# A two-layer decoder: the second layer's mask, recurrence, router and experts regrouped

### Which function is being tuned?

```python
# causal attention: 16 query heads of 128, 4 key/value groups
p = softmax(where(causal, q @ k.T, -1e30)); x = norm(x + (p @ v) @ w_dense)
# recurrence (mLSTM): 16 heads of 16, per batch and head, over 256 x 256 pairs
D = exp(log_D - max_log_D); C = (qh @ kh.T / 4) * D
h = (C / (max(|C.sum(-1)|, exp(-max_log_D)) + 1e-6)) @ vh
h = (h - mean_head) * rsqrt(var_head + 1e-6) * ln_scale; x = norm(x + h)
# router over E=64 masks: the 6 best of each token, regrouped in F=8 experts of K=8
scores = softmax(x @ gate_weight.T); w_dense = scores kept at the top 6
flat = w_dense[:, inv_mapping]          # (T, 8, 8)
scalar = flat.sum(-1); soft = softmax(where(flat == 0, -1e9, flat))
def fused(x, W, qa, qb, scale, w):      # a product and a mixture of 8 low-rank ones
    a = einsum('th,krh->tkr', x, qa); b = einsum('tkr,khr->tkh', a, qb)
    return x @ W.T + scale * einsum('tkh,tk->th', b, w)
def expert(...):                        # all 8 experts see every token, I=176
    xe = x + w @ mask_up_W.T
    return fused(silu(fused(xe, gate)) * fused(xe, up), down)
y = sum_f expert_f * scalar_f + shared_expert(x)   # shared: 352 wide
x = norm(x + y)
```

### What was edited?

Five parts, all in the second layer. Attention: the mask is added and the maximum taken in one VectorE instruction, and ScalarE then reads the scores from SBUF; the first four units are two heads of batch 0 and then of batch 1, begun when the first two token tiles are there. Recurrence: the products of two heads are issued together, each on its 64 rows of the array; the rings are two banks for exponents and four for products. Norm, router and shared expert: the head norm's last steps, the residual, the layer norm, the router and the shared expert run on halves of 512 tokens, partly inside the recurrence block; the six best are found by one `match_replace` in place of an index search and comparisons; the experts' first weights are loaded and cut there. Soft scores: they stand in three stacked copies of 32 rows (high, low, high) for four experts each, and the mask weights likewise (high, high, low), so that one product takes the place of three. Experts: the low-rank products of gate and up each use 64 rows side by side; the loop is unrolled; waits are per piece; one more product group is issued ahead; the sums of two token tiles share a bank.

```diff
+class MaskedAttend(Attend):
+
+
+    def scores(self, pe, n, b, q, key):
+        r = b % 2
+        at_least(pe, self.maxed, n - 1)
+        pe.matmul(self.score_ps[:, r, 0:P], q(0, P), key(0, P), start=True, stop=True)
+        pe.matmul(self.score_ps[:, r, P:P + S], q(P, S), key(0, S), start=True, stop=True).then_inc(self.scored, 1)
+
+    def maxima(self, dve, n, b):
+        r = b % 2
+        at_least(dve, self.turned, n - self.PROBS + 1)
+        dve.wait_ge(self.scored, n + 1)
+        for i, cells in enumerate((slice(0, P), slice(P, P + S))):
+            done = dve.tensor_tensor_reduce(self.probs[:, b, cells], self.score_ps[:, r, cells], self.k.mask_bf[:, cells],
+                                            -1.0, 3e38, ALU.add, ALU.min, self.nmax[:, b, i:i + 1])
+        done.then_inc(self.maxed, 1)
+
+    def exps(self, act, n, b):
+        act.wait_ge(self.maxed, n + 1)
+        act.activation(self.probs[:, b, 0:P], self.probs[:, b, 0:P], ACT.Exp, bias=self.nmax[:, b, 0:1], scale=-1.0,
+                       accum_out=self.total[:, b, 0:1])
+        act.activation(self.probs[:, b, P:P + S], self.probs[:, b, P:P + S], ACT.Exp, bias=self.nmax[:, b, 1:2],
+                       scale=-1.0, accum_out=self.total[:, b, 1:2]).then_inc(self.exped, 1)
...
+        EARLY = 4
+        first = [("x", 0), ("v", 0), ("x", 1), ("v", 1), ("kb", (0, 0)), ("qb", (0, 0)), ("qb", (1, 0)),
+                 ("x", 2)]
+        later = [("x", 4), ("v", 4), ("x", 5), ("v", 5), ("x", 6), ("v", 6), ("x", 7), ("v", 7),
+                 ("k", 4), ("k", 5), ("k", 6), ("k", 7)]
         beside = [[] for _ in range(UNITS)]
-        for u in range(UNITS):
+        beside[0] = [("v", 2), ("kb", (1, 0))]
+        beside[1] = [("x", 3), ("kb", (2, 0)), ("kb", (3, 0)), ("kb", (0, 1)), ("qb", (0, 1)), ("qb", (1, 1)), ("v", 3)]
...
-                    at_least(pe, C_done, n - RING + 1)
-                    b, h = divmod(n, LH)
-                    c, strip = h // 2, h % 2 * STRIP
-                    rows = slice(strip, strip + STRIP)
+                    at_least(pe, C_done, n + 2 - QK_RING)
+                    b, c = n // LH, n % LH // 2
                     for keys_at, x_at, to in ((b * S, slice(b * S, (b + 1) * S), slice(0, S)),
                                               (b * S + P, slice(b * S + P, (b + 1) * S), slice(S, CAUSAL))):
-                        last = pe.matmul(qk_ps[:, n % RING, to], k.key_stack[rows, c, keys_at:keys_at + P],
-                                         k.x_stack[rows, c, x_at], start=True, stop=True, tile_position=(strip, 0))
-                    last.then_inc(qk_done, 1)
+                        for i in range(2):
+                            rows = slice(i * STRIP, (i + 1) * STRIP)
+                            last = pe.matmul(qk_ps[:, (n + i) % QK_RING, to], k.key_stack[rows, c, keys_at:keys_at + P],
+                                             k.x_stack[rows, c, x_at], start=True, stop=True,
+                                             tile_position=(i * STRIP, 0))
+                    last.then_inc(qk_done, 2)
...
+                def mark(half):
+                    ts = tiles(half)
+                    dve.wait_ge(step, n[0])
+                    for t in range(HT * half, HT * (half + 1)):
+                        last = dve.match_replace(rest[:, t, :], top[:, t, :], scores[:, t, :], -1.0)
+                    chain(last)
+                    dve.wait_ge(cleared, 1)
+                    dve.scalar_tensor_tensor(dense[:, ts, 0:E1], left[:, ts, :], 0.0, expo[:, ts, :], ALU.is_lt, ALU.mult
+                                             ).then_inc(dense_done, 1)
...
+                pe.wait_ge(k.sh1_in, 16 * 3)
+                logits(0, (0, 1, 2, 3))
+                shared_up(0)
+                shared_up(1)
+                shared_up(2)
+                tokens.turn(pe, 4)
+                tokens.turn(pe, 5)
+                turn_dense(0)
+                map_dense(0)
+                shared_down(0)
+                tokens.turn(pe, 6)
+                tokens.turn(pe, 7)
+                logits(1, (4, 5, 6, 7))
+                shared_up(3)
+                turn_soft(0)
+                pe.wait_ge(down_read, 2)
+                shared_up(4)
+                turn_dense(1)
+                map_dense(1)
+                shared_up(5)
+                turn_soft(1)
+                shared_down(1)
 
...
+                for i in range(10):
+                    hn.do(dve, B - 1, i)
+                hn.do(dve, B - 2, 10)
+                hn.do(dve, B - 2, 11)
+                hn.residual(dve, 4)
+                hn.residual(dve, 5)
+                activate(0)
+                centre(0)
+                activate(1)
+                choose(0)
+                ln.apply(dve, 4)
+                ln.apply(dve, 5)
+                mark(0)
+                hn.do(dve, B - 1, 10)
+                hn.do(dve, B - 1, 11)
+                hn.residual(dve, 6)
+                hn.residual(dve, 7)
+                activate(2)
+                mask(0)
+                ln.apply(dve, 6)
+                ln.apply(dve, 7)
+                soften(0)
+                shared_sum(0)
+                centre(1)
+                choose(1)
+                mark(1)
+                activate(3)
+                soft_rest(0)
+                activate(4)
+                mask(1)
+                soften(1)
+                activate(5)
+                soft_rest(1)
+                shared_sum(1)
...
-        k.softT = Parts(m, "softT", [P, T])
+        k.softT = [m.sb(f"softT{i}", [3 * SIDE, T], F32R) for i in range(2)]
         k.scalar = m.sb("scalar", [P, NT, F1])
-        k.gate_w1 = m.sb("gate_w1", [P, DC, E1])
+        k.ew = ExpertWeights(m, k, I)
...
+                def low_inputs(n):
+
+                    e, half = divmod(n, 2)
...
+                    soft = k.softT[e // 4][:, half * HALF:(half + 1) * HALF]
                     for c in range(DC):
-                        product(pe, xe_ps[:, c, :], mu[:, r, c * P:(c + 1) * P], k.softT[:, tokens]
-                                ).then_inc(xe_proj, 1)
-                    pe.matmul(a_ps[:, :], rep[:, r, :], k.softT[:, tokens][1], start=True, stop=False)
-                    pe.matmul(a_ps[:, :], rep[:, r, :], k.softT[:, tokens][0], start=False, stop=True
+                        pe.matmul(xe_ps[:, c, :], mu[:, e % 2, c * P:(c + 1) * P], soft, start=True, stop=True
+                                  ).then_inc(xe_proj, 1)
+                    pe.matmul(a_ps[:, :], rep[:, e % 2, :], soft[0:2 * SIDE, :], start=True, stop=True
                               ).then_inc(wrep_proj, 1)
...
+                def gate_up_lora(n):
+                    if n % 2 == 0:
+                        pe.wait_ge(ew.lora_low, n // 2 + 1)
                     pe.wait_ge(aw_low, n + 1)
-                    for j in range(GU):
-                        last = product(pe, gu_ps[:, j, :], lora[:, i // 2, j * P:(j + 1) * P], aw_p[:, :], False, True)
+                    e = n // 2 % 2
+                    for left, right in ((lora.h, aw_p.l), (lora.h, aw_p.h), (lora.l, aw_p.h)):
+                        for j in range(2):
+                            rows = slice(j * KR, (j + 1) * KR)
+                            last = pe.matmul(gu_ps[:, j, :], left[rows, e, j * P:(j + 1) * P], right[rows, :],
+                                             start=False, stop=left is lora.l, tile_position=(j * KR, 0))
...
+                low_inputs(0)
+                factors(0)
+                gate_up(0, 0)
+                low_inputs(1)
+                gate_up(0, 1)
+                gate_up(0, 2)
+                for n in range(N):
+                    gate_up_lora(n)
+                    if n:
+                        down_out(n - 1)
+                    if n + 1 < N:
+                        factors(n + 1)
+                    down_input(n)
+                    if n + 1 < N:
+                        gate_up(n + 1, 0)
+                        if n + 2 < N:
+                            low_inputs(n + 2)
+                        gate_up(n + 1, 1)
+                        gate_up(n + 1, 2)
+                down_out(N - 1)
 
```

More of the change, by code:

```diff
@@ L1160, in of, with q_job @@
         def of(u):
+            if u < EARLY:
+                return u % 2, u % 2, u // 2
             return u // 2, u // 2 % H, u // (2 * H) * 2 + u % 2
+        def q_job(u):
+            step, head, b = of(u)
+            return number["qb", (head, b)] if u < EARLY else number["q", step]
         with nc.Block() as block:
@@ L1240, in job @@
                                              start=c == 0, stop=c == DC - 1)
+                    elif kind == "kb":
+                        g, b = which
+                        pe.wait_ge(k.xT_ready, xT_base + 2 * b + 2)
+                        for c in range(DC):
+                            last = pe.matmul(out[:, 0:S], k.w_kv[:, c, g * HD:(g + 1) * HD],
```

(46 more changed lines are left out.)

1077 lines of the change are left out of this document (610 added, 467 removed).

### What does the profiler show before the change?

The page is one execution under the profiler, slowest core; times in us unless marked ns, Lnnn a source line. Parts: engine busy times, 40 slices in busy tenths (PEclk is TensorE's granted clock), DMA queues, the critical chain, the costliest instruction groups (busy, mean ns, idle before and its releaser), DMA issues. The chain is left out here.

```text
span 1276.9 us, 19839 instructions
## 1 busy us (share of the span) xinstructions
PE 1094.6 (86%) x6152; PEld 878.5 (69%) x6152; DVE 723.5 (57%) x1861; ACT 554.3 (43%) x1526; POOL 473.8 (37%) x508
## 2 busy tenths in 40 slices
PE   4999999999937994789999998999268389999993
PEld 3888888888826993377788885555136277777773
DVE  6777777773653663266566412558544156666664
ACT  1455455552213551366676402667211244444442
POOL 5777777742574444441111001003500332222211
PEclk9999999999968997699999998779577699999997
DMA  9500000000016994150010100000010411111000
GB/s 322 209 20 19 24 25 25 25 1 1 26 57 192 357 339 133 56 177 24 22 59 25 34 1 19 6 1 2 0 41 1 148 50 50 50 50 49 1 1 33
DMA packets 83478, 85.34 MB, mean 67 GB/s; under 512 B 8545, under 2 KB 75943, under 8 KB 83280
## 3 DMA queue, kind: packets, MB, share of 16 engines
q1 hardware_dynamic: 76944, 67.00, 16.5%
q10 hardware_dynamic: 3392, 10.13, 2.0%
q0 software_dynamic: 3072, 7.34, 1.9%
HBM read 63.33 MB, written 22.02 MB: 67 GB/s over the span
## 5 line engine op out<-in xcount | busy, mean ns | idle before, releaser
L484 POOL TENSOR_TENSOR a_qk<-h,a_by_sin 128x512 f32<-128x512 f32 x64 | 88.8, 1388 | 5.0
L266 DVE TENSOR_REDUCE a_nmax<-a_score_ps 128x1 f32<-128x128 f32 x128 | 36.8, 288 | 87.0 <-PE a_score_ps L241 84.7
L290 ACT ACTIVATE a_probsT<-a_turn_ps 128x384 f32<-128x384 f32 x128 | 63.0, 492 | 44.1 <-PE a_turn_ps L249 44.1
L72 PE MATMUL a_proj_ps<-a_x_l,a_w_h 128*128 128x512 f32 x128 | 57.5, 450 | 17.3 <-POOL a_w_l L489 16.9
L1192 POOL TENSOR_TENSOR a_w_l<-a_w,a_w_h 128x256 fp32r<-128x256 f32 x32 | 23.3, 729 | 128.8 <-ACT a_w_h L1353 128.8
L2356 DVE TENSOR_TENSOR m_xe<-m_xe_ps,xT 128x512 f32<-128x512 f32 x32 | 21.9, 691 | 79.4 <-PE m_xe_ps L74 63.8
L381 PEld LDWEIGHTS a_proj_ps<-a_w,xT 128*128 128x128 f32 x512 | 62.1, 192 | 2.6 <-issue 0.6
L274 ACT ACTIVATE y_moe<-a_score_ps,a_nmax 128x128 f32<-128x128 f32 x64 | 23.6, 369 | 92.5 <-DVE a_nmax L267 92.5
L381 PE MATMUL a_proj_ps<-a_w,xT 128*128 128x128 f32 x512 | 62.4, 275 | 0.2 <-DVE hT L437 0.2
L944 POOL TENSOR_TENSOR e_w_l<-e_w,e_w_h 128x512 fp32r<-128x512 f32 x32 | 40.9, 1278 | 51.8 <-ACT e_w_h L1012 51.8
L2215 POOL TENSOR_TENSOR m_mu_l<-m_mu_w,m_mu_h 128x256 fp32r<-128x256 f32 x8 | 5.9, 742 | 143.4 <-ACT m_mu_h L2306 143.4
(11 more groups left out here) (416 smaller groups left out, 3538.1 us busy)
## 6 DMA issues: line engine op xcount, KB each, us to landing
slots<-zeros ACTq DMA_DIRECT2D x4, 2048.0 KB, 16.7
e_rows<-slots SPq DMA_DIRECT2D x32, 256.0 KB, 4.4
e_w<-in_L_ffn_w_dram SPq DMA_DIRECT2D x32, 256.0 KB, 4.6
out_slots<-e_out SPq DMA_DIRECT2D x32, 256.0 KB, 4.1
e_w<-in_L_ffn_w_dram SPq DMA_DIRECT2D x32, 128.0 KB, 4.0
a_w<-in_L_attn_w_q_dram SPq DMA_DIRECT2D x32, 128.0 KB, 2.2
m_up_w<-in_up_dram SPq DMA_DIRECT2D x8, 512.0 KB, 3.9
a_w<-in_L_attn_Wq_dram SPq DMA_DIRECT2D x16, 128.0 KB, 2.2
```

Source lines behind the costliest of these rows:

```text
L72: pe.matmul(out, left[0], right[1], start=start, stop=False)
L266: dve.tensor_reduce(self.nmax[:, b, 0:1], self.score_ps[:, r, 0:P], AX, ALU.max, negate=True)
L290: act.activation(self.probsT[:, b % 2, :], self.turn_ps[:, b % 2, 0:CAUSAL], ACT.Copy).then_inc(self.turned_kept, 1)
L484: pool.tensor_tensor(qk[:, par, 0 if what == "q" else 1, half * HALF:(half + 1) * HALF], by_cos[:, r, :], by_sin[:, r2, :], ALU.add).then_ ...
```

### What were the times without the change?

| | before |
|---|---|
| median of 3 runs | 1276.62 us (1271.68 to 1277.58) |
| profiled execution, its own time | 1278.76 us |
| its span | 1276.9 us |
| TensorE busy | 1094.6 us (86%) |
| VectorE busy | 723.5 us (57%) |
| ScalarE busy | 554.3 us (43%) |
| GpSimd busy | 473.8 us (37%) |
| recurrence, first to last product | 817 to 897.5 us |
| first product of the experts | 1005.2 us |

### What was predicted before the run?

In the second layer TensorE was taken to bound the steady stretches and handoffs between engines the seams. Gains of 42 + 30 + 7 + 6 + 5 = 90 us took 1277 to 1187 us; expected 1188, between 1155 and 1222.

### Did it help?

Run time went down by 8.6%.

The changed kernel takes 1167.03 us, the median of four runs (1163.65 to 1169.81), against 1276.89 us before, also of four: a ratio of 0.9145, 95% interval 0.9117 to 0.9173, 110 us less. The profiled execution took 1168.87 us with a span of 1167.0 us.

A forecast was written before the change was run, and what follows sets the result against it.

The forecast's parts named there:

- the two large terms: Second layer: 42 us less between the recurrence and the experts, and 30 us less over the experts' 16 steps.
- the three small ones: Second layer: 7 us from the causal mask, 6 us at attention's start, 5 us in the recurrence.
- the recurrence: Recurrence: products in pairs may overlap, but their loads stay and VectorE receives more; 5 us less.
- The stretch between recurrence and experts: Last recurrence product to first expert product: 107.7 us becomes about 66, TensorE's 54 staying with some 10 of waits; 42 less.
- An expert step: Experts: a step of 14.7 us loses 1.9 us, 30 us over 16 steps.
- stacked soft scores: Expert step: stacking removes five 512-column products of 0.23 us each, 1.1 us a step.
- low-rank products on halves of the rows: Expert step: up to three more products removed, fewer if weight loads set the pace; 0.2 to 0.7 us.
- the waits, put at 0.4: Expert step: finer semaphores and one addition's wait less give about 0.4 us.
- The mask off TensorE: Attention: TensorE's causal mask costs 0.11 us a unit, 7 us over 64 units; VectorE has room for it.
- The early start of attention: Attention's start, TensorE busy 20.6 of 29 us: beginning on one batch fills part of that, 6 us.
- The feared loss: Seam queues block one another, two-deep rings stall the recurrence, expert steps lengthen to VectorE's chain: 1290 us; slower had chance 0.03.

### Why was the prediction right, and where its terms were not?

The forecast was 1188 us between 1155 and 1222, with 0.95 for faster; measured are 1167.03 us. The direction held, and so did the two large terms and their order; of the three small ones the recurrence, put last, came first. The sum of gains was 90 us, measured are 110. The main causes, with the numbers that show them: the stretch from the recurrence's end to the experts' start fell from 107.2 to 59.1 us because TensorE's waits there fell from 53.6 to 9.8 us, four long ones of 48.9 us together being gone; and the experts fell from 256.7 to 214.0 us because a step takes 12.7 instead of 14.9 us.

- The stretch between recurrence and experts was forecast to shrink by 42 us, on the reading that TensorE's 54 us of work would stay, with 10 us of waits. These make 64 us, where the forecast wrote 66, so its own terms gave 44. The waits came out at 9.8 us. The work did not stay: it took 49.5 us, at a granted clock of 0.88 instead of 0.68. Undoing single parts tells where the gain comes from. With the norm of the last four token tiles put back ahead of the router, the kernel took 1181.2 us, 14.2 more. With the experts' first weights loaded and cut in their own block, 1174.9 us, 7.8 more: a wait of 12.1 us was back, but the router and the shared expert ended 3 to 3.6 us sooner after VectorE's last head of the recurrence. With the index search put back, 1173.9 us, and this stretch grew by 10.9 us. The wait of 7.6 us for the weights of the router and the shared expert went because they are now loaded two blocks earlier; that is read from the timelines and was not undone by itself. The three growths (13.5, 7.5 and 10.9 us; the second counted from the recurrence's start, as the bound between the two stages moved by 1.5 us in that run) and the 7.6 make 39.5 of 48 us. The other 9, such as the norm of the first four tiles inside the recurrence, were not isolated, and single parts need not add up. With nothing changed in this stretch it took 57.1 to 59.1 us from run to run.
- An expert step was forecast to lose 1.9 us: 1.1 by stacked soft scores, 0.2 to 0.7 by low-rank products on halves of the rows, 0.4 by waits. It lost 2.2 in the steady part, and the terms were mis-sized. The stacked scores brought 0.77, read from start times, since a change to or from 64 rows costs about 0.2 us. The halves brought 0.17: with full low-rank products a step took 12.87 us and the kernel 1168.3. The waits brought 1.3 (0.98 in the down products, 0.35 ahead of the low-rank inputs). With one bank for each down product and VectorE's sums in their old order, a step took 13.95 us and the kernel 1183.1. That run undid the banks and the order together. So the waits, put at 0.4, were the largest term. Their size should have been read from the pitches: 24 down products of 0.12 us are 2.9 us, and the timeline before had 3.7 to 4.0. The step of 14.7 us was also read from one of two kinds that alternate; the other took 15.1.
- The forecast took 16 like steps and left out the experts' ends. The first step's approach fell from 16.0 to 12.5 us and the last step with its sums from 16.8 to 13.6, 6.7 us together. Fewer low-rank and soft products and the next half's input issued ahead would do this; it was not isolated. The 15 steps between lost 36.0 us and not 15 times 1.9: 3.9 and 2.7 us in the first two, 3.2 in the last and 2.2 on average in the others.
- The mask off TensorE was forecast at 7 us. Two units take 4.66 instead of 4.89 us, 7.4 in 32 pairs.
- The early start of attention was forecast at 6 us: 11.3 us for all of attention less 7.4 leaves 3.9. It was not undone by itself.
- The recurrence was forecast to gain 5 us by overlapping products. It gained 8.4, mostly by something that the forecast did not have: TensorE's clock stood near 1.2 GHz for 27.7 us before and about 10 us after. That the term came out on the right side is in part luck. The products do overlap: at half clock those of two heads take the 0.69 us that those of one head took before. VectorE's first eight heads, near half clock in both kernels, took 8.4 us instead of 9.7, and this 1.3 us is the share of the overlap and the new rings as far as it can be told from the clock's. The next eight took 7.2 us at full clock instead of 14.5 at half. With the index search put back, the same recurrence had half clock for only 3.5 us, and its first 16 heads took 13.5 us instead of 15.6. The remaining 48, at full clock but for a few us, took 51.7 instead of 51.5, so there the overlap brings nothing. TensorE has slack in them (busy 42.1 of 52.2 us) and waits mostly for VectorE's products, for 8.5 of the 20 us from 850 to 870. Issuing the same two heads' products one after the other kept the overlap and changed neither TensorE's time for them (0.38 us at full clock) nor the kernel's beyond its scatter (1163.5 us). What ended the low clock sooner stays open. That the group of two heads had a part in it isn't excluded, as it was not undone, and the kernel before has one trace.
- The feared loss, queues blocking one another in fixed order, appeared once, in the 3 to 3.6 us by which the router is later for the weights' sake. It is far too small to turn the result.

### What carries over to other kernels?

Read a stage by the waits of the engine that should be busy, and price each by its own row: here four rows made 49 us. For a dense stage compare the pitch with the number of instructions, as waits of half a microsecond that recur each step can outweigh every product saved. A product saved on part of the rows is worth less than its pitch when its neighbours use all rows; group such products, so that the number of rows changes seldom.

### What did the runs show of the hardware?

- A change to products on 64 rows, or back from them, costs about 0.2 us at 2.4 GHz for products of 512 columns: two pitches of 0.32 to 0.34 us start to start instead of 0.23, and 0.43 us behind a single 64-row product, with a change on either side. From 128 to 96 rows the pitch stayed at 0.23 us in every second step and was 0.30 to 0.32 us in the others, for a reason that stays open. Two 64-row products on different halves take the time of one, 0.23 us. The Trainium skill, TensorEngine Tiling (Array Packing), Key Properties, says that tiles operate independently and that changing the tiling mode drains the engine; the trace agrees with both, and these are its prices.
- The granted clock fell to about 1.2 GHz at the start of the recurrence in both kernels, although it was 1.00 for the 16 us ahead (801 to 817 us before, 789 to 805 after). TensorE was idle for some 3 us between the two blocks. It stayed at 0.51 for 27.7 us before, with TensorE busy all the while, for about 10 us after, and for about 3.5 us in the run with the index search, whose recurrence is the same. The Trainium skill, TensorE: Matmul & The Clock Gate, What's actually happening, says that "activity releases the throttle". The trace agrees that the clock rose while TensorE worked, but the profile's busy time did not tell when: it was 27.70 of 27.70 us before the rise. With nothing changed in it, the recurrence took 69.0 us at a mean clock of 0.98, 72.3 at 0.91 and 73.8 to 74.1 at 0.87.
- VectorE's combined addition and minimum over 128 and 256 columns of PSUM takes 356 ns in the mean, and the two plain maxima 350, so adding the mask in it cost 6 ns.
